# Local attention: query products two tiles ahead, key products ahead of the scores, value copies ahead of the key norms

## What was changed

The order of the work on TensorE, ScalarE and VectorE is rearranged. Query products are made two tiles ahead, in mid-tile, after the value products; key products stand ahead of the scores; the value copies stand ahead of the key norms on ScalarE. `xs`, one sequence wide before, becomes two tiles, which are shifted tile by tile. On VectorE the key rotation opens the tile and the query rotation, sums and cap come near its end. The prologue and the last tiles of a layer are adapted. The waits of the query norms move from the capping to the scaling of the queries, and the query rotation waits for that scaling as well.

```diff
--- before.py
+++ after.py
@@ -1234,7 +1234,7 @@
 
     with Stage(nc, name) as s:
         p_ps, s_ps, g_ps, o_ps = (s.ps(n, [128, 2, 512]) for n in ("p", "s", "g", "o"))
-        xs = s.sb("xs", [128, SEQ])
+        xs = s.sb("xs", [128, 2, 128])
         wa, wm = s.sb("wa", [128, WA]), s.sb("wm", [128, WM])
         w_qk = wa[:, 0:2048].rearrange("p (a c) -> p a c", a=4)
         wv, wo, scales = wa[:, 2048:3072], wa[:, 3072:4096], wa[:, 4096:4352]
@@ -1315,20 +1315,19 @@
 
             def project(n, par, kind):
 
-                if kind == 0 and par == 0:
+                if kind == 0:
                     pe.wait_ge(sem["xs_ready"], START + n + 1)
                 pe.wait_ge(sem["m_ready"], START + n * 2 + kind)
                 for b in range(2):
-                    mm = pe.matmul(p_ps[:, b, :], xs[:, par * 128:par * 128 + 128], w_qk[:, 2 * kind + b, :], start=True, stop=True)
+                    mm = pe.matmul(p_ps[:, b, :], xs[:, par, :], w_qk[:, 2 * kind + b, :], start=True, stop=True)
                     mm.then_inc(sem["proj_done"], 1)
 
             def project_values(n, par, guard):
 
                 for c in range(2):
                     guard(c)
-                    at = par * 128 + 64 * c
                     for p in range(2):
-                        mm = pe.matmul(g_ps[rows(p), c, :], xs[:, at:at + 64], wv[:, 512 * p:512 * p + 512], start=True, stop=True)
+                        mm = pe.matmul(g_ps[rows(p), c, :], xs[:, par, 64 * c:64 * c + 64], wv[:, 512 * p:512 * p + 512], start=True, stop=True)
                     mm.then_inc(sem["v_done"], 1)
 
             def turn(n, r, prev):
@@ -1413,16 +1412,13 @@
                 else:
                     pe.wait_ge(sem["vb_even"], START + k * 64)
 
-            def attend(d, n, t, par, prev, nxt):
+            def attend(d, n, t, par, prev, nxt, nxt2):
 
                 if nxt:
-                    project(n + 1, 1 - par, 0)
+                    project(n + 1, 1 - par, 1)
                 scores(n, par)
                 if prev:
                     turn_probs(n - 1, 1 - par, n + 1)
-                if nxt:
-                    project(n + 1, 1 - par, 1)
-                if prev:
                     vb_loaded(d, t, 1 - par)
                     open_values(n - 1)
                     value_products(n - 1, 1 - par)
@@ -1431,6 +1427,9 @@
                         project_values(n + 1, 1 - par, lambda c: pe.wait_ge(sem["pt_kept"], START + n * 2 + c - 1))
                     else:
                         project_values(n + 1, 1 - par, lambda c: pe.wait_ge(sem["t_kept"], START + n * 4 + c + 3))
+                if nxt2:
+                    project(n + 2, par, 0)
+                if nxt:
                     turn(n + 1, 0, prev)
                     turn(n + 1, 1, prev)
                 if prev:
@@ -1476,13 +1475,16 @@
                 project(n0, 0, 0)
                 project(n0, 0, 1)
                 project_values(n0, 0, lambda c: None)
+                project(n0 + 1, 1, 0)
                 for r in range(4):
                     turn(n0, r, False)
-                attend(d, n0, 0, 0, False, True)
-                with pe.Fori(0, NTS // 2 - 1) as j:
-                    attend(d, n0 + j * 2 + 1, j, 1, True, True)
-                    attend(d, n0 + j * 2 + 2, j, 0, True, True)
-                attend(d, n0 + NTS - 1, NTS // 2 - 1, 1, True, False)
+                attend(d, n0, 0, 0, False, True, True)
+                with pe.Fori(0, NTS // 2 - 2) as j:
+                    attend(d, n0 + j * 2 + 1, j, 1, True, True, True)
+                    attend(d, n0 + j * 2 + 2, j, 0, True, True, True)
+                attend(d, n0 + NTS - 3, NTS // 2 - 2, 1, True, True, True)
+                attend(d, n0 + NTS - 2, NTS // 2 - 2, 0, True, True, False)
+                attend(d, n0 + NTS - 1, NTS // 2 - 1, 1, True, False, False)
                 turn_probs(n0 + NTS - 1, 1, n0 + NTS)
                 vb_loaded(d, NTS // 2 - 1, 1)
                 open_values(n0 + NTS - 1)
@@ -1513,10 +1515,14 @@
                     last = act.activation(xs[64:128, b * SEQ + 1:(b + 1) * SEQ], y[64:128, bass.ds(g * GT + b * SEQ, SEQ - 1)], ACT.Copy)
                 last.then_inc(ready, 1)
 
-            def shift_sequence(s):
-
-                act.activation(xs[0:64, :], y[0:64, bass.ds(s * SEQ, SEQ)], ACT.Copy)
-                act.activation(xs[64:128, 1:SEQ], y[64:128, bass.ds(s * SEQ, SEQ - 1)], ACT.Copy).then_inc(sem["xs_ready"], 2)
+            def shift_tile(at, par):
+
+                act.activation(xs[0:64, par, :], y[0:64, bass.ds(at * 128, 128)], ACT.Copy)
+                if par:
+                    last = act.activation(xs[64:128, 1, :], y[64:128, bass.ds(at * 128 - 1, 128)], ACT.Copy)
+                else:
+                    last = act.activation(xs[64:128, 0, 1:128], y[64:128, bass.ds(at * 128, 127)], ACT.Copy)
+                last.then_inc(sem["xs_ready"], 1)
 
             def squares(n, kind):
                 act.wait_ge(sem["ss_ready"], START + n * 2)
@@ -1528,7 +1534,7 @@
             def inverse_norms(n, kind):
 
                 act.wait_ge(sem["ss_ready"], START + n * 2 + kind + 1)
-                act.wait_ge(sem["qr_ready" if kind else "rn_capped"], START + n)
+                act.wait_ge(sem["qr_ready" if kind else "q_ready"], START + n)
                 act.activation(lnr[:, kind, :], ss[:, kind, :], ACT.Ln, scale=float(2 ** 20), bias=tiny[:, :]).then_inc(sem["norm_ln"], 1)
                 act.wait_ge(sem["norm_ln"], START + n * 2 + kind + 1)
                 act.activation(rn[:, kind, :], lnr[:, kind, :], ACT.Exp, scale=-0.5, bias=(ten if kind else thirteen)[:, :]).then_inc(sem["rn_ready"], 1)
@@ -1566,27 +1572,28 @@
                     act.wait_ge(sem["out_y"], START + n)
                     act.activation(ot[:, 4 * r:4 * r + 4, :].rearrange("p i t -> p (i t)"), g_ps[:, r, :], ACT.Copy).then_inc(sem["ot_kept"], 1)
 
-            def attend(n, par, prev, nxt, moved, next_sequence):
+            def attend(n, at, par, prev, nxt, nxt2, nxt3, moved):
 
                 if nxt:
-                    squares(n + 1, 0)
-                    inverse_norms(n + 1, 0)
+                    squares(n + 1, 1)
                 if prev:
                     keep_probs(n - 1)
-                if nxt:
-                    squares(n + 1, 1)
                 exps(n, par)
                 if nxt:
+                    keep_values(n + 1, 1 - par, moved)
                     inverse_norms(n + 1, 1)
-                    keep_values(n + 1, 1 - par, moved)
-                if next_sequence is not None:
-                    shift_sequence(next_sequence)
+                if nxt2:
+                    squares(n + 2, 0)
                 if nxt:
                     keep_turned(n + 1, 1 - par, (0, 1))
                 if prev:
                     keep_out(n - 1)
                 if nxt:
                     keep_turned(n + 1, 1 - par, (2, 3))
+                if nxt3:
+                    shift_tile(at + 3, 1 - par)
+                if nxt2:
+                    inverse_norms(n + 2, 0)
 
             def layer_norm(m, g2, d):
 
@@ -1611,20 +1618,25 @@
                 n0 = d * NTS
                 act.preload_act_table_set(LN_EXP)
                 act.wait_ge(sem["out_added"], START + d * NG)
-                shift_sequence(0)
+                shift_tile(0, 0)
+                shift_tile(1, 1)
                 squares(n0, 0)
                 inverse_norms(n0, 0)
                 squares(n0, 1)
+                keep_values(n0, 0, START + d * (NTS // 2) * 128)
                 inverse_norms(n0, 1)
-                keep_values(n0, 0, START + d * (NTS // 2) * 128)
+                squares(n0 + 1, 0)
                 keep_turned(n0, 0, range(4))
-                attend(n0, 0, False, True, None, 1)
+                shift_tile(2, 0)
+                inverse_norms(n0 + 1, 0)
+                moved = lambda k: START + (d * (NTS // 2) + k) * 128
+                attend(n0, 0, 0, False, True, True, True, None)
                 with act.Fori(0, NTS // 2 - 2) as j:
-                    attend(n0 + j * 2 + 1, 1, True, True, START + (d * (NTS // 2) + j + 1) * 128, None)
-                    attend(n0 + j * 2 + 2, 0, True, True, None, j + 2)
-                attend(n0 + NTS - 3, 1, True, True, START + (d * (NTS // 2) + NTS // 2 - 1) * 128, None)
-                attend(n0 + NTS - 2, 0, True, True, None, None)
-                attend(n0 + NTS - 1, 1, True, False, None, None)
+                    attend(n0 + j * 2 + 1, j * 2 + 1, 1, True, True, True, True, moved(j + 1))
+                    attend(n0 + j * 2 + 2, j * 2 + 2, 0, True, True, True, True, None)
+                attend(n0 + NTS - 3, NTS - 3, 1, True, True, True, False, moved(NTS // 2 - 1))
+                attend(n0 + NTS - 2, NTS - 2, 0, True, True, False, False, None)
+                attend(n0 + NTS - 1, NTS - 1, 1, True, False, False, False, None)
                 keep_probs(n0 + NTS - 1)
```

(35 more changed lines are left out.)

## What the kernel has to compute

```python
def attn_layer(x, Wqkv, qs, ksc, Wo):          # x: shift_tokens(x), 16 x 256 x 128
    q, k, v = jnp.split(x @ Wqkv, 3, -1)       # 16 heads of 64 each
    q = l2norm(q) * qs                         # norm over the 64 of a head
    k = l2norm(k) * ksc
    q = q * cos * scale + rotate_half(q) * sin * scale
    k = k * cos * inv + rotate_half(k) * sin * inv
    out = local_attention(q, k, v)             # windows of 32: each looks at itself and the one before
    return out @ Wo                            # heads joined, 1024 -> 128

for i in range(6):
    x = attn_layer(shift_tokens(x), Wqkv[i], q_scale[i], k_scale[i], Wo[i]) + x
    x = ffn_layer(shift_tokens(x), ...) + x
```

## Baseline

| | |
|---|---|
| time, median of 3 | 8550.95 us (8544.05 to 8556.38) |
| profiled execution | 8535.28 us, its span 8533.5 us |
| mean granted TensorE clock | 0.884 of full speed |
| TensorE matmul busy | 6692.3 us (78%) |
| VectorE busy | 4504.1 us (53%) |
| ScalarE busy | 3874.8 us (45%) |
| GpSimd busy | 1702.4 us (20%) |

### One profiled run, no edit

How to read it: one execution, slowest core, us unless ns; L and a number is a source line. 1 busy time by engine, 2 the same in 40 slices (tenths; PEclk the granted TensorE clock), 3 DMA queues, 4 the chain that set the end, 5 groups by cost and what they waited for, 6 DMA issues and landing times. The chain is left out here.

```text
span 8533.5 us, 199673 instructions
## 1 busy us (share of the span) xinstructions
PE 6692.3 (78%) x80586; PEld 4253.3 (50%) x80586; DVE 4504.1 (53%) x7080; ACT 3874.8 (45%) x7771; POOL 1702.4 (20%) x814
## 2 busy tenths in 40 slices
PE   7998996776777777777777777777777777779776
PEld 4555664554555355545544554555455534345333
DVE  4442114444666466556645664666466646544677
ACT  4553333443444444544444444444444456522454
POOL 2221001112233123223212331333123200000111
PEclk9998997777888888898888888888888989889898
DMA  0000000000000000000000000000000000000000
GB/s 25 0 0 20 0 0 4 0 0 18 19 19 18 21 19 18 25 16 17 18 22 19 18 18 22 19 18 17 23 19 18 18 4 0 5 15 0 7 0 10
DMA packets 64966, 113.33 MB, mean 13 GB/s; under 512 B 21816, under 2 KB 23360, under 8 KB 63304
## 3 DMA queue, kind: packets, MB, share of 16 engines
q1 hardware_dynamic: 64848, 111.60, 4.8%
HBM read 33.93 MB, written 2.10 MB: 4 GB/s over the span
## 5 line engine op out<-in xcount | busy, mean ns | idle before, releaser
L1652 POOL TENSOR_TENSOR ffn_m<-ffn_m 128x1024 f32<-128x1024 f32 x384 | 901.4, 2347 | 3206.0 <-DVE ffn_m L1676 3206.0
L1346 PE MATMUL ffn_g_ps<-ident,ffn_qr 128*128 128x128 f32 x3072 | 568.0, 333 | 673.8 <-ACT ffn_va L1553 670.8
L1346 PEld LDWEIGHTS ffn_g_ps<-ident,ffn_qr 128*128 128x128 f32 x3072 | 454.6, 174 | 842.1 <-issue 834.7
L1322 PE MATMUL ffn_p_ps<-ffn_wa,ffn_xs 128*128 128x512 f32 x1536 | 766.8, 623 | 105.0 <-DVE ffn_m L1676 74.6
L1674 DVE TENSOR_TENSOR ffn_m<-ffn_p_ps,ffn_tab 128x1024 f32<-128x1024 f32 x384 | 470.0, 1224 | 564.6 <-ACT ffn_sq L1525 564.6
L1532 ACT ACTIVATE ffn_lnr<-ffn_ss,ffn_tiny 128x16 f32<-128x16 f32 x384 | 118.0, 307 | 1429.0 <-DVE ffn_ss L1681 1429.0
L433 ACT ACTIVATE attn_e<-attn_st_ps 128x512 f32<-128x512 f32 x768 | 416.8, 595 | 425.8 <-PE attn_st_ps L353 424.1
L1719 DVE TENSOR_TENSOR xn_res<-xn_res,ffn_o_ps 128x128 f32 x192 | 55.2, 288 | 1027.0 <-PE ffn_o_ps L1405 1027.0
L1405 PE MATMUL ffn_o_ps<-ffn_ot,ffn_wa 128*128 128x128 f32 x3072 | 532.7, 329 | 6.3 <-ACT ffn_ot L1567 5.3
L1045 PE MATMUL ffn_h_ps<-ffn_xs,ffn_w 128*128 128x512 f32 x1024 | 482.1, 618 | 33.3 <-ACT ffn_xs L1086 24.8
L1525 ACT ACTIVATE ffn_sq<-ffn_p_ps 128x512 f32<-128x512 f32 x768 | 437.9, 599 | 139.3 <-PE ffn_p_ps L1322 139.3
(11 more groups left out here) (272 smaller groups left out, 13556.8 us busy)
## 6 DMA issues: line engine op xcount, KB each, us to landing
ffn_vb<-ffn_va SPq DMA_DIRECT2D x1152, 64.0 KB, 2.0
ffn_wa<-f_wa SPq DMA_DIRECT2D x6, 2176.0 KB, 8.6
ffn_w<-f_w SPq DMA_DIRECT2D x3, 2048.0 KB
ffn_wm<-f_wm SPq DMA_DIRECT2D x6, 580.5 KB, 3.6
x_res<-x_t SPq DMA_DIRECT2D x1, 2048.0 KB
out_t<-x_res SPq DMA_DIRECT2D x1, 2048.0 KB
ffn_w<-f_w SPq DMA_DIRECT2D x1, 1024.0 KB
load_raw<-c_bf SPq DMA_DIRECT2D x1, 964.0 KB
```

What stands on the lines that cost most here:

```text
L1322: mm = pe.matmul(p_ps[:, b, :], xs[:, par * 128:par * 128 + 128], w_qk[:, 2 * kind + b, :], start=True, stop=True)
L1346: mm = pe.transpose(g_ps[:, r % 2, k * 128:k * 128 + 128], qr[:, r // 2, at:at + 128], ident[:, :])
L1652: pool.tensor_tensor(m1[:, kind, :], m1[:, kind, :], m2[:, kind, :], ALU.add).then_inc(sem["summed"], 1)
```

## Timing with the edit

Run time went down by 11.7%.

The change made the kernel faster: 7550.21 us (7545.1 to 7553.11, 4 runs) against 8552.41 us (8544.05 to 8556.38, 4 runs) on the same chip. The ratio is 0.8829, with a 95% interval of 0.8813 to 0.8844: 1002 us less.

The account below looks back on a forecast made before the run. Latency through in-order queues bounds the tile; TensorE's new loop is 21.14 less 3.48 and about 2, plus 0.7: 16.4 us. Saving 4.74 us times 31 tiles times 6, about 880 us, gives 7670 us, range 7520 to 7900.

Parts of the forecast that it names:

- latency through in-order queues sets the tile: Attention loop: no engine is full; of 21.14 us per tile TensorE is busy 16.6, VectorE 13.2, ScalarE 10.0.
- moving the value copies ahead of the key norms removes the hole: ScalarE's value copies right after the softmax exponential end TensorE's 3.48 us wait before the query transposes.
- 16.4 us, set by TensorE: New tile period: TensorE's loop, 21.14 less 3.48 and about 2, plus about 0.7, is longer than VectorE's 14.9.
- about 2 us for a steadier clock: TensorE, transposes and output projection after the hole: a steadier clock returns about 2 of their 6.32 us.
- 0.7 us for transposes that queue behind the query squares: TensorE's loop: about 0.7 us added per tile for transposes that now queue behind the query squares.
- forecast 4.74: Attention loop: 4.74 us saved per tile, times 31 tiles, times 6 layers, about 880 us.
- the next key products wait for the query rotation in its new place: Query rotation moves to the end of VectorE's tile, so TensorE's next key products wait; no separate size given.
- the 14.9 us put for it: VectorE's loop: 13.2 us less about 1.6 of hidden work, plus 2.55 to rotation, plus about 0.7 for key norms.
- the tile of the forecast: The attention tile before the change that the prediction read, 3015.65 to 3036.79, 21.14 us.
- The forecast way to a slower kernel: VectorE serial: 13.2 us, both 2.4 waits and 3.8 exposed, 21.8 us per tile, about 8670 us; slower 0.03.

## Review

### Why the prediction was right, and what it had too small

**Main cause.** Before, VectorE rotated the keys and divided the previous tile's output before it summed the squares of the keys:

```profile
3024.48 1.22 DVE L1674 TENSOR_TENSOR ffn_m<-ffn_p_ps,ffn_tab 128x1024 f32<-128x1024 f32 x1 [0.27 <-ACT ffn_sq L1525]
...
3026.82 1.21 DVE L1712 TENSOR_TENSOR ffn_on<-ffn_o_ps,ffn_rden 128x1024 f32<-128x1024 f32 x1
3027.95 1.21 DVE L1681 TENSOR_REDUCE ffn_ss<-ffn_sq 128x16 f32<-128x1024 f32 x1
```

ScalarE's key norms waited 3.80 us per tile for those sums, and the value copies, and behind them the copies of the transposed queries, stood after the norms in ScalarE's queue. So TensorE stood still for 3.48 us per tile and then worked on at a lower clock: the granted clock was 1.00 up to the end of the hole, 0.73 over the 6.32 us behind it, and 0.50 of full speed, the level of 1.2 GHz, in 3031.78 to 3033.58. With the key sums moved ahead of the rotation in the kernel before, and nothing else changed, the kernel took 7930.44 us against 8535.13 (ratio 0.9294, 0.9279 to 0.931): more than half of the whole change's gain (0.8829, 0.8813 to 0.8844): 7.1% of 11.7%. Its tile took 18.1 us in the mean, where it had been 21.7: 3.6 us less, nearly the 3.48 us of the hole.

The Trainium skill says that the queues of ScalarE, VectorE and GpSimd are strictly first in, first out ("PSUM — Partial Sum Buffer", section "Engine vs sequencer instructions"). The trace agrees: TensorE's value products started at 3025.05 and ended at 3026.99, and their copies started only at 3029.74, right after the norms, whose wait for the sums of 3.80 us ended at 3029.19.

```profile
3025.05 1.94 PE L1331 MATMUL ffn_g_ps<-ffn_wa,ffn_xs 128*64 128x512 f32 x8
```

**The bound was named rightly, its remedy only in part.** The prediction said that latency through in-order queues sets the tile, and that moving the value copies ahead of the key norms removes the hole, with query products filling TensorE meanwhile. The bound is right. But that swap alone gave 8324.46 us against 8535.13 (ratio 0.9755): the hole went from the query transposes to the output transposes (1.93 us and 2.90 us in two tiles), since the copies between them still stood behind the norms. And the changed kernel without the swap took 7566.49 us (ratio 0.8867), hardly more than with it. As the run with the sums alone moved shows, the earlier sums close the hole by themselves. The prediction saw the wait for them, but not that the change takes them earlier.

**The new tile was sized well, in part by luck.** Predicted were 16.4 us, set by TensorE; measured are 16.2 in the mean, with TensorE busy 91% and VectorE 84% of a stretch of 200 us. The 3.48 us hole is gone as forecast. For the 6.32 us from the query transposes to the next projection the prediction took off about 2 us for a steadier clock and added 0.7 us for transposes that queue behind the query squares, 1.3 us less in all. Against the tile that it was read from, a tile of the changed kernel is only 0.78 us shorter there (5.54). Its saving of 4.82 us (21.14 to 16.32) came close to the forecast 4.74 because the rest of the tile got 0.56 us shorter as well, which the forecast put at nothing; 0.27 of it is the wait of the key products for the query rotation. The prediction also said that the next key products wait for the query rotation in its new place; in the loop they wait for nothing. Whether VectorE by itself could go at the 14.9 us put for it was not tried.

**The clock's return shows in the mean over tiles.** Before, the same stretch varied from 6.25 to 8.28 us, 6.86 in the mean, as the slow clock behind the hole lasted more or less long: the mean granted clock was 0.73 in the tile of the forecast and 0.59 in one of 8.26 us. After the change it is 5.48 in the mean, 1.38 less, with the waits that it now holds: 0.30 to 0.40 us before the output transposes, where 0.7 was forecast, and 0.20 before the projection. Without the waits before these two, the stretch went from 6.72 to 4.94 us, 1.78 less, near the 2 us put for the clock. With the hole filled by products that nobody reads, and ScalarE's wait for the key sums as long as before (3.80 us), the kernel took 8308.13 us against 8535.13 (ratio 0.9734, 0.9718 to 0.9751): that is what the clock costs alone, 227 us.

The Trainium skill says that TensorE's clock is gated by how busy it has been, 1.2 GHz after idling and 2.4 GHz under sustained work ("TensorE: Matmul & The Clock Gate", section "What's actually happening"). The runs agree: the granted clock over 200 us of the loop was 0.89 with the hole, and 1.00 with the hole filled or removed.

**The mis-sized term is the tile before.** The forecast saving was 4.74 us per tile, 880 us in all; measured are 1002. The tile that it was read from took 21.14 us, among the shortest: the mean was 21.7. The saving per tile is 21.7 less 16.2, 5.5 us: 3.48 of the hole, 1.38 of the stretch behind it, and about 0.6 in the rest of the tile. The last three steps of a layer save 9.6 us per layer (12.7, 11.4 and 8.4 us now in the mean, against 21.5, 12.0 and 8.6). 28 tiles times 5.46, plus 9.6, times 6 layers, is 974 us; together with some 3 us from each layer to the next that is the 990 us between the last output adds.

**The forecast way to a slower kernel did not happen.** The prediction named as that way that VectorE becomes serial, with both waits for squares and the wait for the key norms exposed. It did not: VectorE waits 0.56 or 0.85 us for the key squares, 0.54 for the key norms and 1.3 to 1.4 before the query cap.

**What stays open.** The early sums alone gave 18.1 us per tile, the whole change 16.2. The rest of the change, the query products two tiles ahead and the key products first, was not tried by itself; so it is not shown whether the query products, which now stand where the hole was, would cover it without the early sums. Of the 1.9 us, 1.3 lie in the stretch from the query transposes to the next projection (6.76 us against 5.48 in the mean, at a granted clock of 1.00 in both). The traces show what went with it: VectorE's wait of 2.36 us for the query squares at the head of the tile, and TensorE's 0.83 us for the division. How much of the 1.9 us each is worth was not separated.

### What to carry to other kernels

When an engine waits, follow the chain behind the releaser's queue to the first instruction whose inputs had long been ready, and move that one; moving an instruction nearer to the wait may only move the hole. A hole in TensorE cost its length here and the slower work behind it, so count both, and take the period as a mean over many tiles: the tile chosen in this loop was 2% short of the mean, and with it the forecast saving.

### What the runs showed of the hardware

With only the value copies moved ahead of the key norms, holes shorter than the 3.48 us of the kernel before were followed by slower work too: after 1.93 us of idling an output projection of eight records (two to a matmul) took 2.04 us at a granted clock of 0.50, where the next took 1.06 at 1.00. In the kernels whose waits on TensorE were 0.94 us at most in 200 us of the loop, the granted clock over these was 1.00. And a TensorE that worked more, on products that nobody reads, finished 2.7% earlier.
